# Statistics of the next input moved from the projection into the convolutions, column means into the sampling wait, and group products without their zero blocks

## The chip, the cores and the metric

One core of one Trainium2 chip. The metric is the device time of one execution in microseconds, the median over runs. A profiled execution gives the trace: for each engine (PE is TensorE, DVE is VectorE, ACT is ScalarE, POOL is GpSimd, SP the engine that mostly issues DMAs) each instruction with its start, its duration and what ended the idle time ahead of it.

## The reference

The input x is 4 images of 384 channels and 56 x 56 pixels. Two layers follow each other, each added to its input after a group normalization of 32 groups of 12 channels:

```python
x = x + _L0_conv_ref(_gn(x), ...)   # deformable linear attention
x = x + _L1_conv_ref(_gn(x), ...)   # linear attention beside an MLP
...
def _gn(v, G=32, eps=1e-5):
    g = v.reshape(B_, G, C_ // G, H_, W_)
    m = jnp.mean(g, axis=(2, 3, 4), keepdims=True)
    s = jnp.var(g, axis=(2, 3, 4), keepdims=True)
    return ((g - m) / jnp.sqrt(s + eps)).reshape(v.shape)
...
# layer 0, on the normalized x
value = _dwconv(x, w_v, b_v, 1)
query = _dwconv(x, w_q, b_q, 1).reshape(Bx * NH, HC, -1)
key = _dwconv(x, w_k, b_k, STRIDE).reshape(Bx * NH, HC, -1)
off = _dwconv(x, w_off1, b_off1, STRIDE)
... # layer norm, gelu, 384 -> 2: offset
pos = jnp.tanh(offset + ref)
v_sampled = _grid_sample_bilinear(value, pos[..., ::-1])
attn = jnp.einsum('bcm,bcn->bmn', query, key) * SCALE
out = jnp.einsum('bmn,bcn->bcm', attn, v_sampled)
y = jnp.einsum('bchw,oc->bohw', out.reshape(Bx, Cx, Hx, Wx), w_out)
```

In layer 1 the pixels are tokens; a layer norm, two matrix products with a silu between (384 to 1536 to 384), normalized queries and keys, and a projection follow.

## The kernel before

Channels stand on the partitions in three chunks of 128; pixels are cut into 7 strips of 448 (8 rows), one image after the other. Layer 0 of an image needs its group statistics first; layer 1 of the image before is computed at the same time in a loop over the images, in which TensorE multiplies 7 tiles of 448 tokens through the MLP. Layer 0 of the first image has no layer 1 to stand beside: it is the lead-in, the first 320 us, with its own code. Every engine has one instruction stream, written out by hand; semaphores (`s[...]`) order them, and a wait holds up all that stands behind it on that engine. SP's waits hold up the DMAs that it issues.

The lead-in has these stages. Weights are prepared and the statistics of image 0 are taken. `gn_groups` makes means over groups of 12 channels by products with a 384 x 384 block matrix `grp`, 3 x 3 blocks of 128, in two halves (mean, then deviation) with a short VectorE and GpSimd chain between (`gn_coefs`, L1909 on). Then the four depthwise convolutions: TensorE does 19 strip parts as diagonal products (L829), which ScalarE adds a bias to (QA, L1426) and, for the query parts, sends to DRAM (L1429, counted in the semaphores `q_st` and `q_st1`, even and odd parts); VectorE does the rest tap by tap as units (`unit_conv`, L2090): units 4 and 5 are halves of a query chunk (28 rows each), unit 6 two strips of another; their results are sent by SP (`store_front_queries`, L415, 784 KB each, into the same semaphores; AP2, L490). ScalarE and SP send the value pixels to DRAM as `pair_scr`; GpSimd gathers from it by the computed positions (GP, L668); VectorE blends seven sampling tiles (`sample_tile`, L1993 and L1996); TensorE multiplies each with the keys (`key_value`, L901), which gives a 128-column block per chunk, masked per head (`key_value_heads`, MT, L2002) and multiplied with the output weights (`key_value_out`, L945; W2TH and W2TL).

The projection then goes strip by strip: queries come back from DRAM (CQ, two buffers), are split into a high part (ScalarE, CH, L1563) and a low part (VectorE, `project_low`, CL, L2015), TensorE makes 27 products (L783 to L785), VectorE adds the residual input (CX, three buffers; `project_add`, L2022) and takes statistics (L2025), and SP stores the result (`x1_scr`, L471). Beside it in the kernel before: ScalarE issues the loads of the strips of image 1 (X0S, three buffers, `load_x0`, L325), VectorE takes their statistics (`strip_stats`, L1905); TensorE makes the column means of the fc1 weights, 512 columns each (`column_means`, L811), after strips 0 to 2, and VectorE subtracts them (`centre_columns`, L2098). `gn_groups(1, ...)` after the last strip needs the statistics both of the projected strips and of image 1.

On SP the order ahead of the projection is: keys for the products, output weight, values of units 2 and 3 (`store_front_values`, L409), queries of units 4 and 5, unit 6, the loads of queries.

Of the kernel before, what the change touches and what calls it, by code (L numbers as in the profile page):

```python
# [12 lines left out]
P = 128  # L13
C, H, W = 384, 56, 56
KC = C // P
L = H * W
STRIPS = 7
RS = H // STRIPS
T = RS * W
# [54 lines left out]
def build(nc, d, out):  # L74
# [22 lines left out]
    with ctx:  # L97
# [6 lines left out]
        def sb(name, shape, dt=F32, at=top):  # L104
            size = int(np.prod(shape[1:])) * 4
            t = nc.alloc_sbuf_tensor_at(name, shape, dt, offset=at[0])
            at[0] += (size + 31) // 32 * 32
            assert at[0] <= limit, (name, at[0], limit)
            return t
# [38 lines left out]
        at = [shared]  # L148
# [19 lines left out]
        base2 = at[0]  # L168
# [85 lines left out]
        ones = sb("ones", [P, P], at=at)  # L254
        assert at[0] <= base1
        OTP, GEP = sb("OTP", [TK, STRIPS, C], at=[shared]), sb("GEP", [P, KC, NK], at=[base2 + 10368])
        at = [base2]
        X0S = sb("X0S", [P, 3, KC, T], at=at)
        assert at[0] <= stats_at
        GP = [sb(f"GP{i}", [TK, 2, 2, C], at=[a]) for i, a in enumerate((base2, base2 + 6144, xc0_at, xc0_at + 6144))]  # L260


# [58 lines left out]
        def x0_at(g, t):  # L321

            return 16 + slot_at(g - 1, t, 3, 16)

        def load_x0(eng, g, t):  # L325

            if t >= 3:
                eng.wait_ge(s["x0bn"], g * STRIPS + t - 2)
            eng.dma_start(X0S[:, t % 3, :, :].rearrange("p k (r w) -> p k r w", w=W),
                          xin_v[g, :, :, 1 + t * RS:1 + (t + 1) * RS, :]).then_inc(s[f"x0_ld{t % 3}"], 16)  # L330

        KEYS_AT = (3, 5, 7)
        KEY_TURNS = ((2, 2, 0), (2, 2, 1), (5, 0, 0), (5, 0, 1), (7, 1, 0), (7, 1, 1))
# [36 lines left out]
        def _(sp):  # L370
# [33 lines left out]
            def store_front_values(u):  # L404
                kind, k, h = front_unit(u)
                for i in range(len(VG)):
                    r0 = (h * HT + VG0[i]) * TS
                    sp.wait_ge(s["vt_ev"], HEAD + STRIPS + u * 4 + i + 1)
                    sp.dma_start(pair_d[r0:r0 + VG[i] * TS, k * P:(k + 1) * P].rearrange("(s p) c -> p s c", p=TS),  # L409
                                 VP[i][:, 0:VG[i] * P].rearrange("p (s c) -> p s c", c=P)).then_inc(s[f"pair_st{i % 3}"], 16)  # L410

            def store_front_queries(u):
                kind, k, h = front_unit(u)
                sp.wait_ge(s["va"], HEAD + u * 8 + 8)
                sp.dma_start(q_v[:, k, h * HR * W:(h + 1) * HR * W], AP[h][:, :]).then_inc(s[("q_st", "q_st1")[h]], 16)  # L415
# [13 lines left out]
            def load_queries(t):  # L429
                sp.dma_start(CQ[t % 2][:, :, :], q_v[:, :, t * T:(t + 1) * T]).then_inc(s[f"cq_ld{t % 2}"], 16)  # L430
# [49 lines left out]
            sp.wait_ge(s["gtp"], 2 * KC)  # L480
            load_sampling()
            load_output_weight()
            for u in range(2, 4):
                store_front_values(u)
            for u in (4, 5):
                sp.wait_ge(s[("q_st", "q_st1")[u % 2]], (FQ - STRIPS) // 2 * 16)
                store_front_queries(u)
            sp.wait_ge(s["va"], HEAD + 7 * 8)
            sp.wait_ge(s["q_st"], QST[0] - 16)
            sp.dma_start(q_v[:, 1, 5 * T:7 * T], AP2[:, :]).then_inc(s["q_st"], 16)  # L490
            sp.wait_ge(s["q_st"], QST[0])
            sp.wait_ge(s["q_st1"], QST[1])
            load_queries(0)
            load_queries(1)
            sp.wait_ge(s["vs_s"], STRIPS)
            load_residual(0, 0)
# [252 lines left out]
        def _(pe):  # L749
# [12 lines left out]

            def gn_groups(g, pa, pb, between=None):

                pe.wait_ge(s["grp_ld"], g * 16 + 16)
                pe.wait_ge(s["gn_st"], g + 1)
                for ko in range(KC):
                    for ki in range(KC):
                        last = mm(pa[:, 4 * ko:4 * ko + 4], grp[:, ki, ko * P:(ko + 1) * P],
                                  gst[:, ki, :, :].rearrange("p s c -> p (s c)"), start=(ki == 0), stop=(ki == KC - 1))  # L770
                last.then_inc(s["gn_mm"], 1)
                if between is not None:
                    between()
                pe.wait_ge(s["gn_dev"], g + 1)
                for ko in range(KC):
                    for ki in range(KC):
                        last = mm(pb[:, 4 * ko:4 * ko + 4], grp[:, ki, ko * P:(ko + 1) * P],
                                  gdev[:, ki, :, :].rearrange("p s c -> p (s c)"), start=(ki == 0), stop=(ki == KC - 1))
                last.then_inc(s["gn_mm2"], 1)

            def three_pass(o, wh, wl, xh, xl, first, stop):
# [22 lines left out]
            def column_means(q):  # L804

                if q == 0:
                    pe.wait_ge(s["set_sum"], 1)
                    pe.wait_ge(s["set_ones"], 2)
                    pe.wait_ge(s["qa"], HEAD + FQ)
                for k in range(KC):  # L810
                    last = mm(bank[1 + q][:, :], ones[:, :], fc1w[:, k, q * 512:(q + 1) * 512], start=(k == 0), stop=(k == KC - 1))  # L811
                last.then_inc(s["set_ps"], 1)
# [82 lines left out]
            def key_value(g, t, vs=VS):  # L895

                if t == 0:
                    pe.wait_ge(s["b_ld"], g * 32 + 32)
                pe.wait_ge(s["vs_s"], g * STRIPS + t + 1)
                for k in range(KC):  # L900
                    last = mm(bank[7][:, k * P:(k + 1) * P], vs[:, t % 2, k * P:(k + 1) * P], KT7[:, t, k * P:(k + 1) * P],  # L901
                              start=(t == 0 and k == 0), stop=(t == STRIPS - 1), skip_group_check=True)
                last.then_inc(s["mt_mm"], 1)
# [56 lines left out]
                    last.then_inc(s["y0"], 1)  # L960

            for t in range(len(SUM_AT), STRIPS):
                key_value(0, t, VSP)
            key_value_out(0)
            for t in range(STRIPS):
                project_strip(0, t)
                if t < KC:
                    column_means(t)
            gn_groups(1, bank[5], bank[6])

            def image(b, nxt):
# [403 lines left out]
        def _(act):  # L1375
# [214 lines left out]
            project_high(0, 0)  # L1590
            project_high(0, 1)
            key_value_high(0)
            load_x0(act, 1, 0)
            load_x0(act, 1, 1)
            for t in range(2, STRIPS):
                load_x0(act, 1, t)
                project_high(0, t)
                if t == STRIPS - 2:
                    act.wait_ge(s["set_ctr"], 1)
                    fn(W1H[:, :, :], fc1w[:, :, :], ACT.Copy).then_inc(s["w_h"], 1)  # L1600
# [288 lines left out]
        def _(dve):  # L1889
# [7 lines left out]
            dve.memset(bst[:, :, 1, :, :], 1.0)  # L1897
            dve.tensor_reduce(wsum[:, :, :], wconv[:, :, :, :], AX.X, ALU.add)

            def strip_stats(g, t, x=None):  # L1900

                x = X0S[:, t % 3, :, :] if x is None else x
                dve.wait_ge(s[f"x0_ld{t % 3}"], x0_at(g, t))
                for k in range(KC):
                    last = dve.bn_stats(bst[:, k, 0, t, :], x[:, k, :])  # L1905
                last.then_inc(s["x0bn"], 1)
# [170 lines left out]
            def unit_conv(u, first, count):  # L2077

                kind, k, r0, rows, acc = (1, 1, 5 * RS, 2 * RS, AP2)
                if u < 6:  # L2080
                    kind, k, h = front_unit(u)
                    r0, rows, acc = h * HR, HR, AP[h]
                for i in range(first, first + count):
                    if i == 1:
                        dve.wait_ge(s["v0"], 2 * u + 2)
                    else:
                        dve.wait_ge(s["va"], HEAD + u * 8 + i - 1)
                    ky, kx = TAPS[i]
                    o = acc[:, :].rearrange("p (r w) -> p r w", w=W)
                    stt(o, XP[k][:, ky + r0:ky + r0 + rows, kx:kx + W], wfold[:, kind, k, 3 * ky + kx:3 * ky + kx + 1], o,  # L2090
                        ALU.mult, ALU.add).then_inc(s["va"], 1)

            def centre_columns(q):

                dve.wait_ge(s["set_ps"], q + 2)
                for k in range(KC):
                    v = fc1w[:, k, q * 512:(q + 1) * 512]
                    last = tt(v, v, bank[1 + q][:, :], ALU.subtract)  # L2098
                if q == KC - 1:
                    last.then_inc(s["set_ctr"], 1)  # L2100
# [31 lines left out]
            sampling_offsets(0)  # L2132
            unit_conv(4, 1, 2)
            sampling_points(0)
            unit_conv(4, 3, 6)
            for t in range(4):
                sample_tile(0, t, GP, VSP)
            unit_conv(5, 1, 8)
            unit_conv(6, 1, 8)
            for t in range(4, STRIPS):  # L2140
                sample_tile(0, t, GP, VSP)
            key_value_heads(0)
# [7 lines left out]
            tt(WPL[:, :, :], projw[:, :, :], f(WPH[:, :, :]), ALU.subtract)  # L2150
            tt(WQL[:, :, :], qw[:, :, :], f(WQH[:, :, :]), ALU.subtract)
            for t in range(STRIPS):
                if t == STRIPS - 1:
                    strip_stats(1, t)
                project_add(0, t)
                if t + 2 < STRIPS:
                    project_low(0, t + 2)
                if 1 <= t <= KC:
                    centre_columns(t - 1)
                if t < STRIPS - 1:  # L2160
                    strip_stats(1, t)
            dve.wait_ge(s["w_h"], 4)
            dve.wait_ge(s["x1bn"], STRIPS)
            dve.wait_ge(s["x0bn"], 2 * STRIPS)
# [435 lines left out]
```

## Time and profile before

| | |
|---|---|
| median of 3 runs | 2818.56 us (2802.01, 2818.56, 2819.31) |
| profiled execution | 2798.44 us, span 2796.6 us, mean granted clock of TensorE 0.969 |
| TensorE, VectorE, ScalarE, GpSimd busy | 96%, 71%, 42%, 24% of the span |
| DMA | 347.62 MB, mean 124 GB/s |
| lead-in | from 0 to TensorE's first keys of the image loop at 320.4 us |

The share of busy time is an average over the span; the lead-in is read from its own windows and timelines. TensorE's granted clock is given as a share of 2.4 GHz, so 0.50 is 1.2 GHz.

### The profile page before, as it was taken

To read this page: it belongs to the slowest core of one execution; us is meant where nothing else is said; L and a number is where in the kernel's file an instruction comes from. 1 tells how busy PE (TensorE), PEld (TensorE's weight loads), DVE (VectorE), ACT (ScalarE), POOL (GpSimd) and SP (SyncE) were. 2 spreads that over 40 slices of the span, in tenths; PEclk is the share of its full clock that TensorE was granted. 3 is DMA by queue.
4 is the path that set the end of the run, shared out by engine and by line. 5 is a ranking of instruction groups with operands and counts; after the bars stand their busy time and mean duration, and the time that the engine had idled before them with its cause. 6 is when DMAs were issued, how large, how long until landed. Compare 5 with 4: busy or idle time off the path is not lost.

```text
span 2796.6 us, 40255 instructions
## 1 busy us (share of the span) xinstructions
PE 2689.9 (96%) x14382; PEld 2443.0 (87%) x14382; DVE 1980.6 (71%) x2513; ACT 1174.4 (42%) x2039; POOL 658.4 (24%) x219
## 2 busy tenths in 40 slices
PE   6998799999999999999999999999999999999999
PEld 4555799999998899999998899999999899999998
DVE  4988885988887685988887685888887634434343
ACT  3432465444432365444432265444442254333332
POOL 0020142222233042322224033322224033211210
PEclk8998899999999999999999999999999999999999
DMA  5257632343438642333346743243336732112110
GB/s 224 59 149 250 209 120 73 102 107 110 126 93 251 228 131 84 102 102 102 104 122 212 257 130 102 80 117 109 102 102 205 274 104 70 44 44 56 44 43 30
DMA packets 208431, 347.62 MB, mean 124 GB/s; under 512 B 24288, under 2 KB 191840, under 8 KB 205408
## 3 DMA queue, kind: packets, MB, share of 16 engines
q1 hardware_dynamic: 182192, 311.60, 34.0%
q10 hardware_dynamic: 21552, 14.05, 3.4%
q0 software_dynamic: 4480, 19.27, 2.4%
q8 instruction: 123, 2.02, 0.3%
q14 instruction: 84, 0.69, 0.1%
HBM read 241.31 MB, written 103.56 MB: 123 GB/s over the span
## 4 chain that ended last, share of the span: by engine, by line
PE 75%; issue 10%; DMA 5%; POOL 4%; DVE 3%; ACT 2%; SPq 0%; ACTq 0%; DVEq 0%; POOLq 0%
PE bank L783 16%; PE bank L784 16%; PE bank L785 16%; PE bank L829 3%; PE bank L988 3%; PE bank L990 3%; PE bank L989 3%; PE bank L1011 3%; PE bank L1179 3%; DMA r_scr<-rr 2%; POOL rq L704 2%; PE bank L1165 2%; POOL ro L708 1%; PE bank L1123 1%; PE bank L1223 1%
## 5 line engine op out<-in xcount | busy, mean ns | idle before, releaser
L1753 ACT ACTIVATE S<-bank,b1p 128x448 f32<-128x448 f32 x336 | 212.0, 631 | 830.1 <-PE bank L785 787.0
L2395 DVE SCALAR_TENSOR_TENSOR AC<-XV,wfold,AC 128x1568 f32<-128x1568 f32 x288 | 530.2, 1846 | 9.6 <-ACT AC L1785 6.9
L783 PE MATMUL bank<-SH,W2H 128*128 128x448 f32 x1008 | 391.1, 388 | 0.0
L783 PE MATMUL bank<-XRH,W1H 128*128 128x448 f32 x1008 | 378.3, 375 | 0.0
L784 PE MATMUL bank<-SL,W2H 128*128 128x448 f32 x1008 | 374.7, 372 | 0.0
L785 PE MATMUL bank<-SH,W2L 128*128 128x448 f32 x1008 | 374.6, 372 | 0.0
L784 PE MATMUL bank<-XRL,W1H 128*128 128x448 f32 x1008 | 374.3, 371 | 0.0
L785 PE MATMUL bank<-XRH,W1L 128*128 128x448 f32 x1008 | 373.2, 370 | 0.0
L704 POOL TENSOR_TENSOR rq<-qn,nhalf 112x32 f32<-112x32 f32 x28 | 181.9, 6497 | 471.1 <-DVE qn L2334 471.1
L2364 DVE TENSOR_TENSOR SL<-S,SH 128x448 fp32r<-128x448 f32 x336 | 207.4, 618 | 88.6 <-ACT SH L1756 88.6
L708 POOL TENSOR_TENSOR ro<-on,nhalf 112x32 f32<-112x32 f32 x28 | 180.1, 6432 | 299.0 <-DVE on L2355 299.0
L696 POOL TENSOR_TENSOR rk<-kn,nhalf 128x16 f32<-128x16 f32 (+1 forms) x64 | 171.0, 2686 | 281.5 <-DVE kn L2177 281.5
L988 PE MATMUL bank<-WKVH,XH 128*128 128x384 f32 (+1 forms) x600 | 209.0, 348 | 16.9 <-DVE XL L2034 12.1
L783 PEld LDWEIGHTS bank<-XRH,W1H 128*128 128x128 f32 x1008 | 194.3, 193 | 17.8 <-ACT S L1753 1.4
L785 PEld LDWEIGHTS bank<-XRH,W1L 128*128 128x128 f32 x1008 | 192.9, 191 | 17.5
L785 PEld LDWEIGHTS bank<-SH,W2L 128*128 128x128 f32 x1008 | 195.0, 193 | 14.5
L783 PEld LDWEIGHTS bank<-SH,W2H 128*128 128x128 f32 x1008 | 194.8, 193 | 14.3 <-issue 1.7
L784 PEld LDWEIGHTS bank<-XRL,W1H 128*128 128x128 f32 x1008 | 193.6, 192 | 15.1
L784 PEld LDWEIGHTS bank<-SL,W2H 128*128 128x128 f32 x1008 | 195.5, 194 | 12.5 <-issue 0.6
L990 PE MATMUL bank<-WKVH,XL 128*128 128x384 f32 (+1 forms) x600 | 203.2, 339 | 0.0
L989 PE MATMUL bank<-WKVL,XH 128*128 128x384 f32 (+1 forms) x600 | 203.0, 338 | 0.0
L1756 ACT ACTIVATE SH<-S 128x448 fp32r<-128x448 f32 x336 | 194.3, 578 | 16.0 <-ACT S L1753 0.4
(228 smaller groups left out, 5167.1 us busy)
## 6 DMA issues: line engine op xcount, KB each, us to landing
XV<-in_xp SPq DMA_DIRECT2D x36, 870.0 KB, 6.7
XC<-in_xp SPq DMA_DIRECT2D x14, 1682.0 KB, 9.9
CQ<-q_scr SPq DMA_DIRECT2D x28, 672.0 KB
CX<-in_x SPq DMA_DIRECT2D x28, 672.0 KB, 5.2
x_scr<-CX SPq DMA_DIRECT2D x28, 672.0 KB, 5.2
X<-x_scr SPq DMA_DIRECT2D x28, 672.0 KB, 4.2
V<-v_scr SPq DMA_DIRECT2D x28, 672.0 KB, 7.0
Y<-x_scr SPq DMA_DIRECT2D x28, 672.0 KB
```

What stands on the lines that cost most here:

```text
L704: pool.tensor_tensor(rq[:, :], qn[:, :], nhalf[0:TS, :], ALU.pow).then_inc(s["rq_s"], 1)
L708: pool.tensor_tensor(ro[:, :], on[:, :], nhalf[0:TS, :], ALU.pow).then_inc(s["ro_s"], 1)
L783: mm(o, wh, xh, start=first, stop=False)
L784: mm(o, wh, xl, start=False, stop=False)
L785: return mm(o, wl, xh, start=False, stop=stop)
L988: mm(p, xh, WKVH[:, k, c0:c0 + C], start=(k == 0), stop=False)
L989: mm(p, xh, WKVL[:, k, c0:c0 + C], start=False, stop=False)
L990: last = mm(p, xl, WKVH[:, k, c0:c0 + C], start=False, stop=(k == KC - 1))
L1753: fn(S[:, j % 2, :], bank[j % 2][:, 0:T], ACT.Silu, bias=b1p[:, j:j + 1]).then_inc(s["s_s"], 1)
L1756: fn(SH[:, j % 3, :], S[:, j % 2, :], ACT.Copy).then_inc(s["sh"], 1)
L2364: tt(SL[:, j % 3, :], S[:, j % 2, :], f(SH[:, j % 3, :]), ALU.subtract).then_inc(s["sl"], 1)
L2395: stt(o, XV[h][:, ky:ky + HR, kx:kx + W], wfold[:, kind, k, 3 * ky + kx:3 * ky + kx + 1], o, ALU.mult, ALU.add).then_inc(s["va"], 1)
```

## The change

1. X0S and `load_x0` go. SP loads the seven strips of image 1 one after the other into CQ1, the second query buffer, in between the stores of values and queries; each load after the first waits until VectorE has taken the statistics of the one before (`x0bn`). The load of the second query strip waits for all seven. VectorE takes the statistics between the taps of units 4, 5 and 6; six taps of unit 5 now come after the first four sampling tiles.
2. `column_means(0)` to `(2)` stand on TensorE ahead of the key products of sampling tiles 4 to 6; `centre_columns(0)` to `(2)` ahead of the adds of strips 0 to 2.
3. `gn_groups` leaves out the two blocks of `grp` that hold only zeros (chunk 0 with chunk 2): 7 of 9 blocks in each half, in the lead-in and in the image loop.

```diff
@@ SP
-            for u in range(2, 4):
-                store_front_values(u)
-            for u in (4, 5):
-                sp.wait_ge(s[("q_st", "q_st1")[u % 2]], (FQ - STRIPS) // 2 * 16)
-                store_front_queries(u)
+
+            def load_first_strip(t):
+
+                if t >= 1:
+                    sp.wait_ge(s["x0bn"], STRIPS + t)
+                sp.dma_start(CQ1[:, :, :].rearrange("p k (r w) -> p k r w", w=W),
+                             xin_v[1, :, :, 1 + t * RS:1 + (t + 1) * RS, :]).then_inc(s[f"x0_ld{t % 3}"], 16)
+
+            sp.wait_ge(s["wkv_st"], 32)
+            load_first_strip(0)
+            store_front_values(2)
+            load_first_strip(1)
+            store_front_values(3)
+            load_first_strip(2)
+            load_first_strip(3)
+            sp.wait_ge(s["q_st"], (FQ - STRIPS) // 2 * 16)
+            store_front_queries(4)
+            load_first_strip(4)
+            load_first_strip(5)
+            load_first_strip(6)
+            sp.wait_ge(s["q_st1"], (FQ - STRIPS) // 2 * 16)
+            store_front_queries(5)
...
             load_queries(0)
+            sp.wait_ge(s["x0bn"], 2 * STRIPS)
             load_queries(1)
@@ TensorE
             def gn_groups(g, pa, pb, between=None):
 
+                near = ((0, 1), (0, 1, 2), (1, 2))
...
-                    for ki in range(KC):
+                    for ki in near[ko]:
...
             for t in range(len(SUM_AT), STRIPS):
+                column_means(t - len(SUM_AT))
                 key_value(0, t, VSP)
             key_value_out(0)
             for t in range(STRIPS):
                 project_strip(0, t)
-                if t < KC:
-                    column_means(t)
@@ ScalarE
-            load_x0(act, 1, 0)
-            load_x0(act, 1, 1)
             for t in range(2, STRIPS):
-                load_x0(act, 1, t)
                 project_high(0, t)
@@ VectorE
             sampling_points(0)
-            unit_conv(4, 3, 6)
+            strip_stats(1, 0, CQ1)
+            unit_conv(4, 3, 3)
+            strip_stats(1, 1, CQ1)
+            unit_conv(4, 6, 3)
+            strip_stats(1, 2, CQ1)
+            unit_conv(5, 1, 2)
             for t in range(4):
                 sample_tile(0, t, GP, VSP)
-            unit_conv(5, 1, 8)
-            unit_conv(6, 1, 8)
+            strip_stats(1, 3, CQ1)
+            unit_conv(5, 3, 3)
+            strip_stats(1, 4, CQ1)
+            unit_conv(5, 6, 3)
+            strip_stats(1, 5, CQ1)
+            unit_conv(6, 1, 4)
+            strip_stats(1, 6, CQ1)
+            unit_conv(6, 5, 4)
             for t in range(4, STRIPS):
                 sample_tile(0, t, GP, VSP)
...
             for t in range(STRIPS):
-                if t == STRIPS - 1:
-                    strip_stats(1, t)
+                if t < KC:
+                    centre_columns(t)
                 project_add(0, t)
                 if t + 2 < STRIPS:
                     project_low(0, t + 2)
-                if 1 <= t <= KC:
-                    centre_columns(t - 1)
-                if t < STRIPS - 1:
-                    strip_stats(1, t)
```

## Rows read from the trace of the kernel before

**Rows 1.** The page, busy us of each engine, share of the span, instructions

```profile
PE 2689.9 (96%) x14382; PEld 2443.0 (87%) x14382; DVE 1980.6 (71%) x2513; ACT 1174.4 (42%) x2039; POOL 658.4 (24%) x219
```

**Rows 2.** Timeline of DVE, 178 to 245: start us, us, instruction [idle before <-releaser]

```profile
178.81 11.28 DVE L2090 SCALAR_TENSOR_TENSOR AP<-XC,wfold,AP 128x1568 f32<-128x1568 f32 x6
197.11 0.42 DVE L1993 TENSOR_SCALAR VSP<-GP,W 112x384 f32<-112x384 f32 x1 [7.02 <-DMA GP<-pair_scr,IX]
...
207.85 24.43 DVE L2090 SCALAR_TENSOR_TENSOR AP<-XC,wfold,AP 128x1568 f32<-128x1568 f32 x16
...
237.23 1.93 DVE L1996 SCALAR_TENSOR_TENSOR VSP<-GP,W,VSP 112x384 f32<-112x384 f32 x3
240.90 0.56 DVE L2002 TENSOR_TENSOR MT<-bank,head_s 128x384 f32<-128x384 f32 x1 [1.74 <-PE bank L901]
241.38 3.02 DVE L2015 TENSOR_TENSOR CL<-CQ,CH 128x1344 fp32r<-128x1344 f32 x2
244.31 0.55 DVE L2009 TENSOR_TENSOR W2TL<-bank,W2TH 128x384 fp32r<-128x384 f32 x1
```

**Rows 3.** Windows of the lead-in: busy us by engine, PEclk, DMA share, GB/s

```profile
231.00:239.00 8.00, 3.30 (x12) 2.71 (x12) 7.65 (x14) 0.70 (x1) 0.00 (x0) 0.50 0.54 173
...
271.00:280.00 9.00, 6.96 (x31) 5.37 (x29) 9.00 (x16) 1.33 (x1) 0.00 (x0) 1.00 0.99 339
...
296.00:304.00 8.00, 4.89 (x25) 4.25 (x23) 8.00 (x16) 0.00 (x0) 0.00 (x0) 1.00 0.80 275
304.00:312.00 8.00, 5.57 (x26) 5.52 (x26) 5.29 (x13) 0.00 (x0) 0.00 (x0) 0.51 1.03 389
```

**Rows 4.** Timeline of PE, lead-in and last turn of the image loop

```profile
234.63 1.65 PE L901 MATMUL bank<-KT,VSP 112*128 112x128 f32 x6 [7.47 <-DVE VSP L1996]
...
241.60 4.18 PE L945 MATMUL bank<-woT,MT 128*128 128x384 f32 x6 [0.74 <-DVE MT L2002]
246.96 0.47 PE L783 MATMUL bank<-CH,W2TH 128*128 128x448 f32 x1 [1.17 <-DVE W2TL L2009]
...
252.47 2.73 PE L811 MATMUL bank<-fc1w,ones 128*128 128x512 f32 x6
...
305.68 3.97 PE L769 MATMUL bank<-gst,grp_s 128*128 128x4 f32 x18 [4.79 <-DVE gst L1912]
...
2225.68 2.06 PE L769 MATMUL bank<-gst,grp_s 128*128 128x4 f32 x18
```

**Rows 5.** Timeline of DVE in the projection

```profile
261.97 1.67 DVE L1905 BATCH_NORM_STATS2 bst<-X0S 128x6 f32<-128x448 f32 x3
...
266.73 1.54 DVE L2015 TENSOR_TENSOR CL<-CQ,CH 128x1344 fp32r<-128x1344 f32 x1
268.19 1.88 DVE L2098 TENSOR_TENSOR fc1w<-fc1w,bank 128x512 f32<-128x512 f32 x3
269.98 1.67 DVE L1905 BATCH_NORM_STATS2 bst<-X0S 128x6 f32<-128x448 f32 x3
...
302.41 1.67 DVE L2025 BATCH_NORM_STATS2 bst<-CX 128x6 f32<-128x448 f32 x3
```

**Rows 6.** DMA issues, 130 to 330: count, KB each, median us to landing

```profile
X0S<-in_x ACTq DMA_DIRECT2D x7, 672.0 KB, 9.9
```

**Rows 7.** Line 433, the loads of CX from the input: landing times

```profile
DMA to landing us min/median/max: 3.9/5.2/7.8
```

**Rows 8.** Waits of the SP queue: us in total, times, longest

```profile
SPq L415 <- DMA q_scr<-QA: 33.1, 1, 33.1
```

**Rows 9.** Timeline of SP, query stores and loads

```profile
223.26 0.81 SPq L415 DMA_DIRECT2D q_scr<-AP  x2
...
234.78 0.91 SPq L430 DMA_DIRECT2D CQ<-q_scr  x2
```

**Rows 10.** Timeline of ACT

```profile
227.20 4.51 ACT L1588 ACTIVATE fc1w<-fc1w,lng 128x1536 f32<-128x1536 f32 x3 [5.92 <-PE bank L800]
...
240.94 1.32 ACT L1563 ACTIVATE CH<-CQ 128x1344 fp32r<-128x1344 f32 x1 [0.35 <-DMA CQ<-q_scr]
```

More of the change, by code:

```diff
@@ L256, in build @@
         OTP, GEP = sb("OTP", [TK, STRIPS, C], at=[shared]), sb("GEP", [P, KC, NK], at=[base2 + 10368])
-        at = [base2]
-        X0S = sb("X0S", [P, 3, KC, T], at=at)
-        assert at[0] <= stats_at
         GP = [sb(f"GP{i}", [TK, 2, 2, C], at=[a]) for i, a in enumerate((base2, base2 + 6144, xc0_at, xc0_at + 6144))]
@@ L323, in x0_at @@
             return 16 + slot_at(g - 1, t, 3, 16)
[L325 to L330, printed above, removed]
         KEYS_AT = (3, 5, 7)
@@ L767, in gn_groups @@
                 for ko in range(KC):
-                    for ki in range(KC):
+                    for ki in near[ko]:
                         last = mm(pa[:, 4 * ko:4 * ko + 4], grp[:, ki, ko * P:(ko + 1) * P],
-                                  gst[:, ki, :, :].rearrange("p s c -> p (s c)"), start=(ki == 0), stop=(ki == KC - 1))
+                                  gst[:, ki, :, :].rearrange("p s c -> p (s c)"), start=(ki == near[ko][0]), stop=(ki == near[ko][-1]))
                 last.then_inc(s["gn_mm"], 1)
@@ L775, in gn_groups @@
                 for ko in range(KC):
-                    for ki in range(KC):
+                    for ki in near[ko]:
                         last = mm(pb[:, 4 * ko:4 * ko + 4], grp[:, ki, ko * P:(ko + 1) * P],
-                                  gdev[:, ki, :, :].rearrange("p s c -> p (s c)"), start=(ki == 0), stop=(ki == KC - 1))
+                                  gdev[:, ki, :, :].rearrange("p s c -> p (s c)"), start=(ki == near[ko][0]), stop=(ki == near[ko][-1]))
                 last.then_inc(s["gn_mm2"], 1)
@@ L1898, in _, with strip_stats @@
             dve.tensor_reduce(wsum[:, :, :], wconv[:, :, :, :], AX.X, ALU.add)
-            def strip_stats(g, t, x=None):
-                x = X0S[:, t % 3, :, :] if x is None else x
+            def strip_stats(g, t, x):
                 dve.wait_ge(s[f"x0_ld{t % 3}"], x0_at(g, t))
```

## The prediction

> **What bounds the kernel now.** I read the page's busy shares first, then the windows of the lead-in, then one timeline for each engine, then the waits of the SP queue. Over the whole span TensorE is busy 96% [rows 1], and the loop over the images runs against it. The change touches almost only the lead-in ahead of that loop, where TensorE is not the limit, so every microsecond by which the lead-in ends earlier or later goes straight into the total. Three stretches matter.
>
> In the sampling wait VectorE sets the pace: from 207.85 it does 16 convolution taps without a gap until 232.3, then the last three sampling tiles to 239.16 [rows 2]. TensorE meanwhile has little to do and its clock is at half rate (granted 0.50, 1.2 GHz, after a stretch in which it was busy 3.3 of 8 us) [rows 3].
>
> In the projection of the seven strips, from TensorE's first strip at 246.96 [rows 4] to the end of VectorE's last statistics at 304.1 [rows 5] (57.1 us), VectorE repeats statistics, adds, statistics, split and column subtraction every 8.01 us: 269.98 less 261.97 [rows 5]. DMA is just as full: 0.99 busy at 339 GB/s [rows 3]. Each strip moves four transfers of 672 KB (one of them in [rows 6]: CX, CQ, the statistics' X0S, the store of x1), 2.75 MB, in those 8 us.
>
> In the short chain of the group means TensorE runs cold again: granted 0.51 in the window that holds it [rows 3], 3.97 us for the 18 small products [rows 4].
>
> **The change, part by part.** Times are those of the profiled execution: 2798.44 us for a span of 2796.6.
>
> Strips taken out of the projection. X0S and its statistics leave every strip. VectorE's round loses 1.59 us (three groups of the round take 4.76 us, 261.97 to 266.73) and, after the third strip, also the 1.8 us of the column subtraction: 6.4 us for the first three strips, then 4.6. TensorE loses the column means there (2.73 us for six instructions [rows 4]) and needs 5.5 us for the 27 matmuls of a strip (246.96 to 252.47, where the means begin). DMA falls to three transfers, 2.06 MB, and at 339 GB/s needs 6.1 us. So the first strip takes about 6.1, two follow at 6.4, four at between 5.5 (TensorE) and 6.1 (DMA), and 1.6 of statistics close it: 42.5 to 44.9 us. I take 43.5, a gain of 13.6. At the low end all seven run at TensorE's 5.5 plus 2.2 of tail: 40.7. At the high end transfers get only the 275 GB/s of the last window before the end [rows 3]: 7.5 us a strip, 52.7. The Trainium skill (DMA: Bandwidth & Descriptors, Specifications) gives about 358 GB/s as the limit of HBM for one core, which would make it 5.8 us a strip and the loop 1.2 us shorter than at 339; this trace shows 389 GB/s in one window [rows 3], above that limit, so the rows' own rate for these strips stands.
>
> Strips put into the convolutions. All seven go through one buffer, CQ1, and each load waits on SP until VectorE has read the strip before. I follow VectorE in the new order with 1.88 us a tap (six in 11.28), 1.17 for a tap of unit 6 (24.43 less eight of 1.88, over eight), 1.59 a strip and 2.3 a sampling tile [rows 2]. From 178.81: strip 0, three taps, strip 1, three taps, strip 2 and two taps of unit 5 end at 198.6. Loads 0 to 2 are covered: load 0 is issued right after the output weight, and 1 and 2 have 5.6 us of taps in front of their readers against 5.2 for the same shape and source [rows 7]. Before, VectorE stood 7.0 us here for the first gather, which ended at 197.1 [rows 2]; so strips 0 to 2 and two taps cost only 1.5 us, and since the four tiles took 10.7 us (197.1 to 207.9) where four of 2.3 would be 9.2, gathers set their end, which I leave at 207.9. Their hurry on the DMA queues may cost the gathers up to 2 us more; I put none. Strip 3 and three taps follow, until 215.1.
>
> Then comes the part that I think decides. On SP, load 4 stands behind the wait on q_st and the store of unit 4's queries. In the trace before, SP stands 33.1 us at that very wait [rows 8], and the store goes out at 223.26 [rows 9], because the semaphore counts the last query strip that ScalarE sends once TensorE has done its convolution. Nothing in the change makes that earlier, but for the 0.9 us of the first group products (below). So load 4 cannot be issued before 223.7. For its landing I take the nearest row: two transfers of 672 KB issued from 234.78 [rows 9] let ScalarE start on the second at 240.94 [rows 10], 6.1 us later. That gives 229.3. By single loads of this shape (3.9 to 7.8 [rows 7]) it is 227.6 to 231.5. The Trainium skill (DMA: Bandwidth & Descriptors, Anatomy of one DMA — SWDGE (gpsimd) path) fits 2.0 us plus the bytes over 436 GB/s, measured on another queue; for the store and the load together that is an estimate of 5.4 us, 0.7 less; for one load it gives 3.6 where the row's median is 5.2, so I keep the row. VectorE therefore stands from 215.1 to 229.3, 14.2 us, with its taps of unit 5, unit 6 and the last three tiles queued behind, and TensorE and ScalarE behind those.
>
> After it: strip 4 to 230.9, three taps to 236.5 (load 5, 5.2 us, is covered), strip 5 to 238.1, four taps to 242.8, load 6 at 243.3, strip 6 to 244.9, four taps to 249.6, three tiles to 256.5. Before it was 239.16 [rows 2]: 17.3 us later. The second store of queries now waits behind load 6, to about 238.5, and is long done when the query loads need it.
>
> Column means in the sampling wait. The first runs after ScalarE's scaling, 227.20 to 231.7 [rows 10], far ahead of tile 4, and costs nothing. The second and third stand between the last three key products. At full clock they are 2.5 us each against 2.3 us between tiles, at half clock some 5. A key product now takes 1.65 at half clock [rows 4]. Followed through, the last key product ends 2.4 us later than without them at full clock and 9 later if all is at half clock. TensorE has been idle for some 15 us before tile 4, so it starts at half rate and then works nearly without a gap; I take 4. In return TensorE is warm for the output weights (4.18 us at half clock [rows 4]), so that VectorE's own work bounds the step: the head product, two splits (3.02 [rows 2]) and three subtractions of 0.55, some 5.2 us instead of the 6.06 from 240.90 to 246.96. The projection starts 17.3 + 4 - 0.9 = 20.4 us later, near 267.4.
>
> Zero blocks left out. Of 18 instructions 14 remain in each half. Cold, after the projection, 4 of 18 of 3.97 us is 0.9, twice: 1.8. Hot, 2.06 us [rows 4] gives 0.45, twice, in the first statistics and in three turns of the image loop, where TensorE is busy all the time: 0.9 and 2.6. Together 5.3 us.
>
> ScalarE's seven load issues disappear beside work that waits anyway: nothing.
>
> **Sum.** +20.4 for the later projection, -13.6 for the shorter one, -5.3 for the group blocks: +1.5 us. The profiled execution becomes 2799.9. The three runs have a median of 2818.56, 20.1 above it, and a lowest of 2802.01; on the median the forecast is 2820. Without any change, runs of this kernel differ by 0.6%, so a difference under about 1% can hardly be told from none.
>
> **Rivals.** Cover holds: if load 4 were on time, only four strips less two taps (2.6 us), the column means (4 - 0.9) and the two gains would count: 5.7 - 13.6 - 5.3 = -13.2, some 2805. For it speaks that strips 0 to 3 do fit; against it stands the 33.1 us of the wait itself [rows 8]. I give 0.10.
>
> Slow landing, the one that ends slower: if the loads of strips 4 to 6 land as the old ones did in the projection, 9.9 us in the median [rows 6], nothing covers them, since each is issued only after the strip before is read. Strip 4 starts 4.3 later, strip 5 waits 9.9 - 5.64 = 4.3, strip 6 9.9 - 4.7 = 5.2 instead of 0.5: 13.3 us more, +14.8, some 2833. It decides from a landing of 5.6 us. For it speak the stores of 784 KB beside loads 4 and 6; against it, that DMA in the window from 231 to 239 is only 0.54 busy [rows 3]. I give 0.17.
>
> Projection held by transfers: it takes 52.7 instead of 43.5, as worked out above; +10.7, some 2829. I give 0.13. It has the window at 275 GB/s for it, and against it that DMA there was only 0.80 busy [rows 3], so that something else held it.
>
> **How the numbers follow.** The forecast has 0.60. Its own bounds (landing of load 4 from 227.6 to 231.5, column means 2.4 to 9, loop 41 to 45, gathers up to 2 later) give -6 to +10 us about 2820. Below, the range takes in the case where cover holds on the median and the forecast on the lowest of the runs; above, slow landing: 2797 to 2834. A gain of over 1% needs some 28 us, which only the covered case on the lowest runs reaches: 0.03. A loss of over 1% needs slow landing with cold column means and a slow projection together: 0.03.
>
> **What the profile would show.** VectorE with one idle stretch of about 14 us ahead of strip 4's statistics, put down to a DMA; SP's load 4 right behind the store of queries near 223.7; the sampling's end near 256; the column means at 232 and again from 253, the projection from first matmul to last statistics in 42 to 45 us; the group products at 14 instructions. I am wrong if VectorE reaches strip 4 with its data there, if the projection still takes 8 us a strip, or if the image loop itself changes by more than the 2.6 us.

## The result and the profile after

| | kernel before | changed kernel |
|---|---|---|
| median of 12 runs each, on one chip | 2812.09 us | 2824.28 us |
| profiled execution, time (span) | 2798.44 (2796.6) us, as above | 2822.12 (2820.2) us |
| the changed kernel over the kernel before | | 1.0048, 95% interval 1.0031 to 1.0064 |

The changed kernel is half a per cent slower: 12 us, where the forecast was +1.5. It came in 4 us above the forecast time and inside its range, in part by luck: the forecast was counted from the median of three runs, 2818.56, and the twelve runs beside the changed kernel have 2812.09. The base was 6.5 us too high, which made up for most of the 10.7 us by which the change was forecast too small. The profile of after shows which terms of the sum held and which didn't.

The page's busy shares, the row that answers to [rows 1]: 40 products fewer on TensorE, busy times within 1 us of before, and a longer span.

```profile
span 2820.2 us, 40175 instructions
PE 2689.4 (95%) x14342; PEld 2439.2 (86%) x14342; DVE 1980.1 (70%) x2513; ACT 1175.1 (42%) x2039; POOL 658.2 (23%) x219
```

VectorE's timeline of the lead-in, answering to [rows 2, 5]. The first and the last row are the folded weights ahead of the convolutions and those behind the projection; between them lies everything that the change touches but the group products of the first statistics and of the image loop.

```profile
55.21 0.24 DVE L1944 TENSOR_SCALAR wfold<-wconv,coefA 128x36 f32<-128x36 f32 x1
...
177.96 1.67 DVE L1909 BATCH_NORM_STATS2 bst<-CQ 128x6 f32<-128x448 f32 x3
...
203.27 0.42 DVE L1997 TENSOR_SCALAR VSP<-GP,W 112x384 f32<-112x384 f32 x1 [2.67 <-DMA GP<-pair_scr,IX]
...
211.38 1.67 DVE L1909 BATCH_NORM_STATS2 bst<-CQ 128x6 f32<-128x448 f32 x3
212.97 5.61 DVE L2094 SCALAR_TENSOR_TENSOR AP<-XC,wfold,AP 128x1568 f32<-128x1568 f32 x3
232.61 1.68 DVE L1909 BATCH_NORM_STATS2 bst<-CQ 128x6 f32<-128x448 f32 x3 [14.02 <-DMA CQ<-in_x]
...
246.41 1.68 DVE L1909 BATCH_NORM_STATS2 bst<-CQ 128x6 f32<-128x448 f32 x3 [0.40 <-DMA CQ<-in_x]
...
257.65 1.93 DVE L2000 SCALAR_TENSOR_TENSOR VSP<-GP,W,VSP 112x384 f32<-112x384 f32 x3
265.09 0.56 DVE L2006 TENSOR_TENSOR MT<-bank,head_s 128x384 f32<-128x384 f32 x1 [5.51 <-PE bank L910]
...
277.34 0.62 DVE L2026 TENSOR_TENSOR CX<-CX,bank 128x448 f32<-128x448 f32 x1 [1.18 <-PE bank L794]
277.88 1.67 DVE L2029 BATCH_NORM_STATS2 bst<-CX 128x6 f32<-128x448 f32 x3
...
284.31 1.67 DVE L2029 BATCH_NORM_STATS2 bst<-CX 128x6 f32<-128x448 f32 x3
...
314.06 1.67 DVE L2029 BATCH_NORM_STATS2 bst<-CX 128x6 f32<-128x448 f32 x3
315.82 1.36 DVE L1916 BATCH_NORM_AGGREGATE gst<-bst 128x2 f32<-128x42 f32 x6
...
327.33 0.24 DVE L1944 TENSOR_SCALAR wfold<-wconv,coefA 128x36 f32<-128x36 f32 x1
```

The one long idle stretch stands where it was forecast: 14.02 us ahead of strip 4, put down to the load of CQ. SP's timeline, answering to [rows 9], shows why. The store of unit 4's queries goes out at 226.79, the load of strip 4 right behind it. The rows at 158.89 and 179.66 are the loads of strips 0 and 1.

```profile
158.89 0.64 SPq L478 DMA_DIRECT2D CQ<-in_x  x1
...
179.66 0.40 SPq L478 DMA_DIRECT2D CQ<-in_x  x1
180.10 7.10 SPq L399 DMA_DIRECT2D pair_scr<-VP  x4
187.37 7.65 SPq L478 DMA_DIRECT2D CQ<-in_x  x2
226.79 0.34 SPq L405 DMA_DIRECT2D q_scr<-AP  x1
227.18 14.62 SPq L478 DMA_DIRECT2D CQ<-in_x  x3
```

The SP queue's wait ahead of that store, answering to [rows 8], is still there (us in total, times, longest). The second row has SP's waits for VectorE's statistics ahead of the loads of strips; the longest is the one ahead of strip 1, up to 179.66:

```profile
SPq L405 <- DMA q_scr<-QA: 31.7, 1, 31.7
SPq L478 <- DVE bst L1909: 29.4, 5, 9.2
```

TensorE's timeline, answering to [rows 4]: the column means (L820) between the last key products (L910), the output weights, the first strip of the projection, and the group products with 14 instructions instead of 18.

```profile
200.74 0.91 PE L910 MATMUL bank<-KT,VSP 112*128 112x128 f32 x6 [2.25 <-DVE VSP L2000]
...
205.70 0.94 PE L910 MATMUL bank<-KT,VSP 112*128 112x128 f32 x6 [1.80 <-DVE VSP L2000]
...
212.69 11.44 PE L838 MATMUL bank<-XC,diag 128*128 128x448 f32 x30
...
238.06 5.41 PE L820 MATMUL bank<-fc1w,ones 128*128 128x512 f32 x6 [4.60 <-ACT fc1w L1596]
255.05 1.65 PE L910 MATMUL bank<-KT,VSP 112*128 112x128 f32 x6 [11.59 <-DVE VSP L2000]
256.49 4.65 PE L820 MATMUL bank<-fc1w,ones 128*128 128x512 f32 x6
260.98 0.83 PE L910 MATMUL bank<-KT,VSP 112*128 112x128 f32 x6
261.65 2.74 PE L820 MATMUL bank<-fc1w,ones 128*128 128x512 f32 x6
264.23 0.83 PE L910 MATMUL bank<-KT,VSP 112*128 112x128 f32 x6
265.80 2.17 PE L954 MATMUL bank<-woT,MT 128*128 128x384 f32 x6 [0.74 <-DVE MT L2006]
270.04 0.47 PE L792 MATMUL bank<-CH,W2TH 128*128 128x448 f32 x1 [2.06 <-DVE W2TL L2013]
...
271.27 0.58 PE L793 MATMUL bank<-CL,W2TH 128*128 128x448 f32 x1
...
274.34 0.36 PE L793 MATMUL bank<-CL,W2TH 128*128 128x448 f32 x1
...
317.33 2.19 PE L778 MATMUL bank<-gst,grp_s 128*128 128x4 f32 x14 [3.84 <-DVE gst L1916]
320.27 3.15 PE L786 MATMUL bank<-gdev,grp_s 128*128 128x4 f32 x14 [0.74 <-DVE gdev L1927]
```

The windows of after, answering to [rows 3] (busy us by engine, then PEclk, DMA share, GB/s):

```profile
263.00:271.00 8.00, 5.20 (x20) 3.10 (x19) 5.91 (x9) 1.57 (x4) 0.00 (x0) 0.97 0.63 215
271.00:279.00 8.00, 8.00 (x35) 7.37 (x34) 6.26 (x11) 1.33 (x1) 0.00 (x0) 0.81 0.58 226
279.00:287.00 8.00, 7.22 (x37) 6.47 (x36) 8.00 (x13) 1.33 (x1) 0.00 (x0) 1.00 0.99 322
```

And among the DMA issues the seven strip loads, the row that answers to [rows 6, 7]: 5.5 us to landing in the median, so they came like the old loads of CX and not like those of X0S.

```profile
CQ<-in_x SPq DMA_DIRECT2D x7, 672.0 KB, 5.5
```

**How the lead-in is compared below.** Profiles of one kernel differ in when their first folded weights come (55.0 to 57.3 us; in the profiles compared in the last section TensorE's clock ahead of them differs), so the measure is the stretch from there to the folded weights behind the projection. Before it was 261.1 us, by these rows of VectorE's timeline of before:

```profile
57.26 0.24 DVE L1940 TENSOR_SCALAR wfold<-wconv,coefA 128x36 f32<-128x36 f32 x1
...
318.31 0.24 DVE L1940 TENSOR_SCALAR wfold<-wconv,coefA 128x36 f32<-128x36 f32 x1
```

In three more profiles with an unchanged lead-in, from the experiments, it was 260.8, 261.6 and 263.9. Their mean is 261.9, their scatter some 1.5 us. In after it is 272.1 us (55.21 to 327.33), in a second profile of the same kernel 272.7. So the lead-in costs 10.5 us, 0.37%, and that alone lies inside the interval of the measured ratio.

### The profile page after: what moved, and what is told of

The parts are those of the page before. It is cut to its first block, busy times and chain, and to the rows that moved or that the text cites. A ratio compares the mean times of both kernels' runs of the same rounds, so it can differ in the third digit from the quotient of the medians.

```text
span 2820.2 us, 40175 instructions
## 1 busy us (share of the span) xinstructions
PE 2689.4 (95%) x14342; PEld 2439.2 (86%) x14342; DVE 1980.1 (70%) x2513; ACT 1175.1 (42%) x2039; POOL 658.2 (23%) x219
## 4 chain that ended last, share of the span: by engine, by line
PE 69%; issue 11%; DMA 8%; POOL 4%; DVE 4%; ACT 3%; SPq 1%; ACTq 0%; DVEq 0%; POOLq 0%
PE bank L792 15%; PE bank L793 14%; PE bank L794 14%; PE bank L838 4%; DMA r_scr<-rr 3%; PE bank L996 3%; PE bank L998 3%; PE bank L997 3%; PE bank L1019 3%; POOL rq L712 2%; PE bank L1187 2%; DMA x_scr<-CX 1%; PE bank L1173 1%; POOL ro L716 1%; PE bank L1131 1%
## 5 line engine op out<-in xcount | busy, mean ns | idle before, releaser
L794 PEld LDWEIGHTS bank<-SH,W2L 128*128 128x128 f32 x1008 | 194.1, 193 | 14.2
## 6 DMA issues: line engine op xcount, KB each, us to landing
XC<-in_xp SPq DMA_DIRECT2D x14, 1682.0 KB, 10.5
```

Source lines behind the costliest of these rows:

```text
L794: return mm(o, wl, xh, start=False, stop=stop)
```

## The experiments

Each ratio is to the kernel before, run beside it on the same chip; in brackets its 95% interval. "Stretch" is the measure above (261.9 before).

| run | ratio | stretch, us |
|---|---|---|
| e1_early_loads | 0.9991 [0.9972, 1.0010] | 255.0 |
| e2_means_back | 1.0053 [1.0035, 1.0071] | 277.3 |
| e4_nine_blocks | 1.0037 [1.0018, 1.0056] | 270.2 |
| e6_first_mean | 0.9993 [0.9974, 1.0012] | 255.1 |
| e10_lead_best | 1.0017 [0.9998, 1.0035] | 256.1 |
| e3_zero_blocks | 1.0021 [1.0003, 1.0039] | 259.4 |
| e7_lead_blocks | 1.0034 [1.0015, 1.0053] | 257.6 |
| e8_loop_blocks | 1.0008 [0.9991, 1.0025] | 263.9 |
| p1_before_pad | 0.9995 [0.9982, 1.0007] | 261.6 |
| p2_lead_pad | 0.9993 [0.9979, 1.0007] | 259.6 |
| b0_once_more | 0.9996 [0.9983, 1.0010] | 260.8 |
| a0_once_more | 1.0053 [1.0036, 1.0071] | 272.7 |

**The place of load 4 on SP's queue.** The changed kernel with two loads moved ahead of the wait:

```
             load_first_strip(3)
+            load_first_strip(4)
+            load_first_strip(5)
             sp.wait_ge(s["q_st"], (FQ - STRIPS) // 2 * 16)
             store_front_queries(4)
-            load_first_strip(4)
-            load_first_strip(5)
             load_first_strip(6)
```

> The changed kernel with loads 4 and 5 issued ahead of SP's wait on q_st instead of behind it; load 6 stays behind the store of unit 4's queries. Queue order (my theory): VectorE's wait of 14.0 us ahead of strip 4 goes, the three sampling tiles end near 246 instead of 259.5, but the column means, which cannot start before 238, then end the wait, so the head product comes 11 to 13 us earlier, not 14, and the time falls by about 12 us against the changed kernel, to about the kernel before (ratio 0.998 to 1.002). Slow landing (rival): the loads themselves are slow and each waits for the one before, so issuing earlier leaves waits of 4 to 5 us at strips 4, 5 and 6 and gains under 5 us. Image loop (rival): the extra time lies behind the lead-in, and the ratio stays near 1.005.

VectorE's timeline of this kernel: strips 4 and 6 now wait 0.22 and 1.64 us, strip 5 not at all, and the merged table comes at 248.47 instead of 265.09.

```profile
217.32 1.68 DVE L1909 BATCH_NORM_STATS2 bst<-CQ 128x6 f32<-128x448 f32 x3 [0.22 <-DMA CQ<-in_x]
...
232.36 1.68 DVE L1909 BATCH_NORM_STATS2 bst<-CQ 128x6 f32<-128x448 f32 x3 [1.64 <-DMA CQ<-in_x]
...
248.47 0.56 DVE L2006 TENSOR_TENSOR MT<-bank,head_s 128x384 f32<-128x384 f32 x1 [2.93 <-PE bank L910]
```

Its SP timeline: the store of queries goes out when it did in after (226.79), but now the loads don't stand behind it.

```profile
186.51 32.88 SPq L478 DMA_DIRECT2D CQ<-in_x  x4
226.10 0.34 SPq L405 DMA_DIRECT2D q_scr<-AP  x1
```

The merged table comes 16.5 us earlier, counted from the first folded weights (55.11 here, 55.21 in after), not the 11 to 13 that I had expected: the column means do end the wait, but the second of them now takes 2.74 us, at full rate, where it took 4.65. The stretch falls by 17.1 us against after, and the ratio from 1.0048 to 0.9991. The wait behind the store of queries is what made the change slower; the rest of the change then shortens the lead-in by 6.9 us. Of these 6.9 us (0.25%) the ratio shows 0.09%; its interval allows for both.

**The column means.** The changed kernel with the means back behind strips 0 to 2:

```
             for t in range(len(SUM_AT), STRIPS):
-                column_means(t - len(SUM_AT))
                 key_value(0, t, VSP)
...
                 project_strip(0, t)
+                if t < KC:
+                    column_means(t)
```

VectorE's subtraction of the means moves one strip later with them.

> The changed kernel with the column means back behind strips 0 to 2 and their subtraction one strip later, as in the kernel before. My account: the head product follows the last tile by about 1.8 us instead of 5.6, a gain of 3.8; the output weights run cold again (0.9 lost), and TensorE needs 7.7 us instead of VectorE's 6.4 for each of the first three strips (3.9 lost): within 2 us of the changed kernel. A rival that makes the moved means the main loss expects a gain of 8 us or more.

The wait ahead of the merged table falls from 5.51 to 1.74 us, as before the change, but the output weights take 4.18 us again instead of 2.17, and VectorE's rounds in the projection are 8.15 and 7.98 us between the first three strips' statistics (275.76, 283.91, 291.89). The stretch is 4.9 us longer, the ratio the same as the changed kernel's. Moving the means gained a little in the lead-in and nothing that the time shows.

Between both lies a kernel with e1's early loads, only the first mean in the sampling wait, the other two behind strips 0 and 1, and their subtractions after the splits of strips 3 and 4:

```
             for t in range(len(SUM_AT), STRIPS):
-                column_means(t - len(SUM_AT))
+                if t == len(SUM_AT):
+                    column_means(0)
                 key_value(0, t, VSP)
...
                 project_strip(0, t)
+                if t < KC - 1:
+                    column_means(t + 1)
```

> The kernel with the early loads, with only the first column mean in the sampling wait and the other two behind strips 0 and 1. My account: the last key product then follows the last tile by 0.8 to 1.8 us instead of 4.9, 2.5 us are lost in the projection since TensorE needs 7.7 us for two strips where VectorE needs 6.4; the lead-in ends 0 to 2 us earlier than with the early loads alone, 8 to 10 us earlier than before. If the moved means were a main loss, it would be 5 us or more.

It has e1's stretch and e1's ratio; the 0 to 2 us that it was to gain on e1 don't show.

**The zero blocks.** Four kernels: the kernel before with the zero blocks left out everywhere; with them left out in the lead-in alone; in the image loop alone; and the changed kernel with all nine blocks. The core of the second and third (`between` is given in the loop only; the third has `is not None`):

```
-                near = ((0, 1), (0, 1, 2), (1, 2))
+                near = ((0, 1), (0, 1, 2), (1, 2)) if between is None else ((0, 1, 2),) * KC
```

> The kernel before with nothing changed but the zero blocks left out (7 of 9 in each half). My sum: 0.9 us at the start, 1.8 in the cold products behind the projection (the changed kernel showed 2.6 for that stretch, with a clock still warm), 2.6 in the image loop: 5 us faster, ratio 0.997 to 0.999. Image loop (rival): shorter group products disturb the loop and cost 5 us or more, ratio above 1.001.

> The kernel before with the zero blocks left out in the lead-in alone; the image loop keeps all nine. Both theories: about 3 us faster (the profile with the blocks left out everywhere had the coefficients of the first group products 0.9 and those behind the projection 3.2 us earlier), ratio near 0.999.

> The kernel before with the zero blocks left out in the image loop alone. Plain sum: 0.9 us less in each of three turns, 2.6 us faster, ratio near 0.999. Loop gives it back (formed after the run with the zero blocks alone came out 0.2% slower): the shorter products only let TensorE reach later waits earlier and the loop loses 5 us or more, ratio 1.001 to 1.003.

> The changed kernel with all nine blocks again. My sum: 5 us slower than the changed kernel, ratio to before about 1.0065. Image loop (rival): faster than the changed kernel, ratio near 1.002.

In the lead-in the products did get shorter: 14 instructions took 2.99 and 3.15 us in e7, where 18 took 3.97 and 4.00 before. The stretch fell to 259.4 and 257.6, and with p2 below to 259.6: 3.0 us in the mean. In the loop, statistics to folded weights take 11.5 us a turn instead of 12.4. But no ratio shows a gain: 1.0021, 1.0034 and 1.0008, and the changed kernel is no slower with all nine blocks (1.0037) than without. The interval of e7 lies above one, although its stretch is 4.3 us shorter.

The best of both, e6 with nine blocks in the image loop and seven in the lead-in (the line above added to e6):

> The same with nine blocks in the image loop, seven in the lead-in. Plain sum: 2.6 us slower than with seven everywhere. Loop gives it back: 5 us faster than that, ratio to before near 0.996.

It came out at 1.0017, not below e6. No run is left that speaks for shorter products in the loop costing time: e10 has the long ones and is no better, e8 has the short ones and is no worse than before.

**Whether the place of the loop's instructions matters.** What e3, e7 and e10 lost must lie behind the lead-in. One thing that changes for the loop without a change of its work is where its instructions stand in TensorE's program. So 64 waits that are satisfied already were put where TensorE stands idle, into the kernel before (p1) and into e7 (p2), where they bring the loop back to its old place (the trace counts the 64 waits as 32 instructions: 40255 in the kernel before, 40287 in p1, 40223 in e7, 40255 in p2):

```
+            for i in range(64):
+                pe.wait_ge(s["const_ld"], CONSTS * 16)
             for t in range(len(SUM_AT), STRIPS):
                 key_value(0, t, VSP)
```

> The kernel before, all work kept, with 64 waits on TensorE that have long been satisfied, placed where TensorE stands idle in the sampling wait. They lengthen TensorE's program ahead of the image loop by as much as the zero blocks left out in the lead-in shortened it (2048 bytes), so the loop's instructions stand elsewhere and do the same. Theory that the place of the loop's instructions sets how long the loop takes: ratio to before of 1.002 to 1.004 (or as much below one). Rival, that 0.3% between two programs is the scatter of single programs and runs: 0.999 to 1.001, lead-in end at 318 us as before.

> The kernel before with the zero blocks left out in the lead-in alone, and 64 satisfied waits on TensorE that put the image loop's instructions back to exactly where they stand in the kernel before. The lead-in should end 5 us earlier, at 313 us, as without the waits. Theory of the place: the loop keeps its length and the gain shows, ratio 0.998 to 0.999. Rival, that the loop gives the gain back whatever its place, since a turn is paced by something that does not start earlier: 1.000 or above, as without the waits (1.0034).

p2 at 0.9993 speaks for the place against e7's 1.0034; p1 at 0.9995 speaks against it. With two programs the question isn't settled.

**The scatter, and the result again.** The kernel before against itself, and the changed kernel once more:

> The kernel before, unchanged, measured against itself as if it were a new kernel. Every theory expects 1.000; how far the ratio and its interval lie from one is the scatter with which all the other ratios have to be read. If it is off by 0.002 or more, the ratios of 1.002 to 1.005 of the other runs tell nothing.

> The changed kernel, unchanged, measured again beside the kernel before. If its 1.0048 is its own, it comes out at 1.003 to 1.0065 again, with the wait ahead of strip 4 at 14 us and the lead-in's end 9 us later than before. If it was the scatter of a set of runs, it falls to 1.000 to 1.002. By the sum of the lead-in alone (9 us of 2800) it would be 1.0032.

The unchanged kernel came out at 0.9996, once and on one chip; a difference of 0.2% is larger than this scatter. The changed kernel is slower again, by as much as the first time.

## Why the prediction was right, and which terms were off

**The deciding step held.** "Load 4 stands behind the wait on q_st": forecast 14.2 us of VectorE's time, measured 14.02, and 15.00 in the second profile. Its length held because both of its ends came some 5.5 us later than forecast, by the chain told below. e1 takes away that order alone and gets it all back. The rival in which cover holds fell with it, and so did slow landing: strips 5 and 6 waited 0 and 0.40 us.

**The sum of the lead-in was about 6 us short.** Counted from the first folded weights, against the profile of before; two numbers are the two profiles of the changed kernel, one is the profile of after:

| term | forecast | measured |
|---|---|---|
| last sampling tile | +17.3 | +22.5 |
| column means, merged table | +4 | +3.8 |
| output weights to first strip | -0.9 | -1.1 |
| start of the projection | +20.4 | +25.1, +25.8 |
| length of the projection | -13.6 | -11.4, -12.4 |
| group products behind it | -1.8 | -2.6, -1.7 |
| sum | +5.0 | +11.1, +11.7 |

The step that failed is "gathers set their end, which I leave at 207.9". I had up to 2 us for the hurry of the first loads and "put none". The fourth tile ended at 211.4 with a lead-in that had begun 2.05 us earlier: 5.6 us later. The chain can be read from row to row. The load of strip 1 waits on SP until VectorE has read strip 0 and goes out right ahead of SP's last four stores of value pairs (179.66, 180.10), as the load of strip 0 does ahead of the four before them (158.89, 159.58). ScalarE's next values, which need the buffer that such a store reads, waited 3.33 us for a store in after, and 0.46 us in before, for something else; these are the rows of the two timelines of ScalarE, after first:

```profile
186.27 0.60 ACT L1498 ACTIVATE VP<-bank 112x512 f32<-112x512 f32 x1 [3.33 <-DMA pair_scr<-VP]
184.19 0.60 ACT L1490 ACTIVATE VP<-bank 112x512 f32<-112x512 f32 x1 [0.46 <-ACT QA L1426]
```

Counted from the first fold, they came 4.1 us later. The gathers, which need these values, were issued 4.2 us later; the first of them in after and in before:

```profile
190.51 1.47 POOL L676 DMA_INDIRECT GP<-pair_scr,IX  x1 [63.61 <-issue]
188.36 2.74 POOL L668 DMA_INDIRECT GP<-pair_scr,IX  x1 [59.36 <-issue]
```

TensorE takes the key products of tiles 0 to 3 between its convolution strips, in order; it waited 2.25 and 1.80 us there, and its last 30 convolution products began at 212.69 instead of 209.16, which is 5.6 us. The store of queries follows them (+5.6), then load 4, then all that VectorE does. In the forecast gathers and store of queries stood in separate paragraphs, and the second was held at its old time; that TensorE's convolutions wait for the tiles was missed. So was the order on SP: the forecast follows what stands behind load 4, but not the stores of values behind loads 0 and 1. No run moved these two loads, so how much each of them costs is read from the rows and not tested; e1 has them too, and its store of queries is 5.0 us late (226.10, with the first fold at 55.11).

**The projection** was forecast at 43.5 and took 45.7 and 44.7 us. Its rounds came as forecast: 6.43 us between the first two strips' statistics (277.88, 284.31), against 6.4. The first strip took 7.8 us to its statistics (270.04 to 277.88) instead of 6.1, and that is most of the difference: TensorE's clock fell back. It had come through the last column mean and the output weights at 0.97, stood idle for 2.06 us, and fell to half rate 0.5 us into the strip: nine products 0.37 us apart (270.55 to 273.88) instead of 0.20, 1.5 us in all, and VectorE's additions waited for the strip's results, 1.18 us for the last. I had expected warm column means to leave it warm. Transfers hardly held the projection: where DMA was 0.99 busy it moved 322 GB/s, near the 339 of the forecast, and the rounds there were VectorE's. Only the split of the last strip waited, 2.37 us for ScalarE's part, which had itself waited 1.82 us for its load of queries; in the second profile it waited 0.82 us.

**The column means** were right in size (3.8 for 4), and so was the landing of load 4: 5.4 us after its issue (227.18 to 232.61), where 5.6 was held (223.7 to 229.3). The Trainium skill (DMA: Bandwidth & Descriptors, Anatomy of one DMA — SWDGE (gpsimd) path) fits 2.0 us plus the bytes over 436 GB/s for transfers that GpSimd issues, an estimate of 3.6 us for one load of this size; the trace of after, in which SP issues the loads and other transfers run beside them, doesn't agree: 5.5 us in the median.

**The image loop** was to gain 2.6 us. The products in it are shorter, 0.9 us a turn, but no ratio shows it. Over all runs the stretch explains the ratios of the kernels that lost: 10.3 and 10.9 us or 0.37% and 0.39% in the changed kernel (measured 0.48% and 0.53%), 8.4 us or 0.30% in e4 (0.37%), 15.5 us or 0.55% in e2 (0.53%). It doesn't explain all of those that should have gained: e1 and e6 show 0.1% of 0.25%, with intervals that reach the 0.25%, but e3, e7 and e10 are 0.2 to 0.3% slower than before with stretches 2.5 to 5.8 us shorter. Only p2 has what its stretch gives (0.07% of 0.08%). So a lead-in that ended later cost what it seems to, and of those that ended earlier three (e3, e7, e10) show no gain, and in the others the gain isn't clear of noise. Whether the loop gives it back through the place of its code (p2 for, p1 against) or through transfers that meet differently stays open. Single profiles can't show it: the loop, from the folded weights to the start of VectorE's last output, took 2487.4 us in one profile of the changed kernel and 2470.3 in the other.

One place of that scatter can be seen, in the last turn. After, with the merged table 40.9 us behind the previous output:

```profile
2176.27 1.68 DVE L1909 BATCH_NORM_STATS2 bst<-X0Q 128x6 f32<-128x448 f32 x3 [6.59 <-DMA X0Q<-in_x]
2190.08 0.42 DVE L1997 TENSOR_SCALAR VS<-G,W 112x384 f32<-112x384 f32 x1 [1.90 <-DMA G<-pair_scr,IX]
2194.20 0.56 DVE L2006 TENSOR_TENSOR MT<-bank,head_s 128x384 f32<-128x384 f32 x1 [1.74 <-PE bank L910]
```

The same kernel once more, where it is 37.0 us:

```profile
2162.96 1.68 DVE L1909 BATCH_NORM_STATS2 bst<-X0Q 128x6 f32<-128x448 f32 x3 [3.67 <-DMA X0Q<-in_x]
...
2180.05 0.56 DVE L2006 TENSOR_TENSOR MT<-bank,head_s 128x384 f32<-128x384 f32 x1 [1.03 <-PE bank L910]
```

A strip's load that VectorE awaits 2.9 us longer, and a gather that it awaits at all, go with 3.9 us of the span here, and the kernel is the same.

## What to carry to other kernels

A transfer that an engine issues in order is as late as the wait ahead of it: look for the longest wait in the queue's own rows (33.1 us here) before counting what covers the load, and put early loads ahead of it. A load that is put ahead of a chain of stores, with its own wait, can also delay whatever those stores feed (4.2 us at the gathers here, by the rows); follow that chain to its end, through every engine that takes its work in a fixed order, or hold no time in it as given. Where profiles of one kernel differ by as much as the gain that is hoped for, measure the changed stretch from a mark at its start, and run the unchanged kernel against itself before reading tenths of a per cent.

## What the runs showed of the hardware that was not expected

In the window from 263 to 271 of after TensorE was busy 5.20 of 8 us at a granted clock of 0.97. It stood idle for the last 2.06 us ahead of the projection, and its products came at half rate from 0.5 us into the first strip, for some 3 us (270.55 to 273.88; 273.46 to 276.45 in the second profile of the kernel). A gap of the same 2.06 us stands ahead of the 12 products before the first group products. In after these took 4.14 us (granted clock 1.00 from 43.5 to 47.5), in the second profile of the same kernel 5.83 us (0.63). So the length of the gap alone doesn't say whether the clock falls.

Two programs with the same work, e7 and p2, which differ by 64 satisfied waits, came out at 1.0034 [1.0015, 1.0053] and 0.9993 [0.9979, 1.0007], on two chips, each against the kernel before on its own; the same waits in the kernel before changed nothing (0.9995). The intervals don't meet, and no cause for it was shown.
